# GpSimd's order of work within a step of the state-space scan, in a four-stage kernel on one core

### Which function is being tuned?

```python
step: h = h * dA_t[:, :, None, None] + dtx_t[..., None] * B_t[:, :, None, :]
      y_t = jnp.einsum('bhpn,bhn->bhp', h, C_t)
y = jnp.swapaxes(ys, 0, 1) + D[None, None, :, None] * xh
y = y.reshape(batch, L, D_INNER) * jax.nn.silu(z)
return residual + jnp.einsum('bli,di->bld', y, out_proj_w)
```

### What was edited?

In GpSimd's list `gate` and `low_weights` stand ahead of `masked`, and `low_weights` ahead of `gate`. For the last expert alone (step 15) `low_weights` stays at the end of the step. `low_weights_of` wraps the piece so that it runs for the named experts only; inside the hardware loop, where the step is a register, the first entry always runs and the second never does. No operation is added or taken away, and no wait is changed.

```diff
@@ -1820,6 +1820,14 @@
                 nc.gpsimd.tensor_tensor(c.ewl[:, bass.ds(e, 1), :], ew[:, pp, :].unsqueeze(1),
                                         c.ewh[:, bass.ds(e, 1), :], ALU.subtract).then_inc(ew_split, 1)
 
+            def low_weights_of(experts):
+
+                def piece(r, q):
+                    if not isinstance(r, int) or 2 * r + q in experts:
+                        if isinstance(r, int) or K - 1 not in experts:
+                            low_weights(r, q)
+                return piece
+
             def slots_copies():
                 pool.wait_ge(seh_ready, 2)
                 chain(pool, copied, nc.gpsimd.tensor_copy(c.seZ[:, :], c.seh[:, :]), 1)
@@ -1829,8 +1837,9 @@
 
             nc.gpsimd.memset(xs[:, 0, :, :, 0:HALO], 0.0).then_inc(zeroed, 1)
             nc.gpsimd.memset(st[:, :, :, :], 0.0).then_inc(zeroed, 1)
-            periods(pool, ((weigh, 0), (fade, 0), (once(K - 1, slots_copies), 0), (decays, 2), (masked, 1), (gate, 0),
-                           (low_weights, 0)), K)
+            periods(pool, ((weigh, 0), (fade, 0), (once(K - 1, slots_copies), 0), (decays, 2),
+                           (low_weights_of(range(K - 1)), 0), (gate, 0), (masked, 1),
+                           (low_weights_of(range(K - 1, K)), 0)), K)
             pool.wait_ge(pr_ready, K)
             pool.wait_ge(st_step, K)
             pool.wait_ge(gt_ready, K)
```

### What did one profiled run look like?

One profiled execution on the slowest core, in us unless ns is written; L12 is line 12 of the kernel. 1 busy time (PEld: TensorE's weight loads), 2 busy tenths in 40 slices (PEclk: granted clock), 3 DMA queues, 4 the chain that ended last, 5 costly groups with the idle time before them and its releaser, 6 DMA issues. The chain is left out here.

```text
span 890.1 us, 18512 instructions
## 1 busy us (share of the span) xinstructions
PE 824.4 (93%) x6101; PEld 558.3 (63%) x6101; DVE 643.0 (72%) x1548; ACT 624.0 (70%) x1374; POOL 420.6 (47%) x343
## 2 busy tenths in 40 slices
PE   6689999998889999899999999998889999989998
PEld 6567777776565445766666566664565444856665
DVE  5667777676776664788885699999676655677874
ACT  2788777774757676888887555452766767888887
POOL 3268888886532221422221789887442222422222
PEclk8899999999999999999999999999899999999999
DMA  6101111110000000000000000000000000000000
GB/s 157 36 12 44 36 35 35 35 35 19 1 1 1 1 1 1 2 1 1 1 1 1 1 1 0 0 0 1 1 1 1 1 1 0 3 7 20 25 23 27
DMA packets 22240, 12.79 MB, mean 14 GB/s; under 512 B 3300, under 2 KB 22168, under 8 KB 22168
## 3 DMA queue, kind: packets, MB, share of 16 engines
q1 hardware_dynamic: 17608, 10.28, 4.1%
q10 hardware_dynamic: 4560, 1.58, 0.8%
HBM read 9.76 MB, written 2.10 MB: 13 GB/s over the span
## 5 line engine op out<-in xcount | busy, mean ns | idle before, releaser
L1087 POOL TENSOR_TENSOR moe_el<-moe_e,moe_eh 128x512 f16<-128x512 f32 x42 | 48.6, 1157 | 172.4 <-ACT moe_e L1026 168.3
L621 POOL TENSOR_TENSOR moe_el<-moe_e,moe_eh 128x512 f16<-128x512 f32 x42 | 48.6, 1158 | 158.4 <-ACT moe_e L605 158.4
L930 DVE TENSOR_REDUCE moe_mx<-moe_M 128x1 f32<-128x512 f32 x128 | 83.2, 685 | 35.8 <-PE moe_M L784 35.7
L602 ACT ACTIVATE moe_eh<-moe_L,sc 128x512 f16<-128x512 f32 x128 | 88.0, 688 | 26.7 <-PE moe_L L482 25.6
L1023 ACT ACTIVATE moe_eh<-moe_L 128x512 f16<-128x512 f32 x128 | 76.2, 596 | 33.3 <-PE moe_L L772 33.3
L549 DVE TENSOR_REDUCE moe_comb_mx<-moe_M 128x1 f32<-128x512 f32 x112 | 75.6, 684 | 13.9 <-PE moe_M L457 13.9
L951 DVE TENSOR_TENSOR moe_el<-moe_L,moe_eh 128x512 f16<-128x512 f32 x86 | 58.5, 684 | 32.3 <-ACT moe_L L1029 32.1
L2104 PE MATMUL att_CUM<-att_kv,upto 128*128 128x360 f32 (+1 forms) x192 | 78.3, 503 | 1.8 <-POOL att_kv L2190 0.7
L537 DVE TENSOR_TENSOR moe_el<-moe_L,moe_eh 128x512 f16<-128x512 f32 x86 | 59.1, 688 | 28.5 <-ACT moe_L L609 28.3
L2190 POOL TENSOR_TENSOR att_kv<-att_qk,att_vx 128x1152 f32<-128x1152 f32 x32 | 69.6, 2174 | 20.1 <-DVE att_qk L2217 17.9
L609 ACT ACTIVATE moe_L<-moe_L,sc 128x512 f32<-128x512 f32 x86 | 56.9, 662 | 2.8
(11 more groups left out here) (373 smaller groups left out, 2575.9 us busy)
## 6 DMA issues: line engine op xcount, KB each, us to landing
ssm_ew<-in_Wg SPq DMA_DIRECT2D x16, 128.0 KB, 2.1
ssm_ew<-in_Wu SPq DMA_DIRECT2D x16, 128.0 KB, 2.2
ssm_ew<-in_Wd SPq DMA_DIRECT2D x16, 128.0 KB, 2.3
out<-x_res SPq DMA_DIRECT2D x16, 128.0 KB, 2.0
x_res<-in_x_dram ACTq DMA_DIRECT2D x4, 256.0 KB, 6.4
x_res<-in_x_dram SPq DMA_DIRECT2D x4, 256.0 KB, 5.7
se_nat<-in_slot_embeds ACTq DMA_DIRECT2D x1, 512.0 KB, 11.4
front_wp_nat<-in_in_proj_w SPq DMA_DIRECT2D x1, 384.0 KB, 9.2
```

What stands on the lines that cost most here:

```text
L602: nc.scalar.activation(self.eh[:, r, :], bank[:, :], ACT.Exp, bias=c.sc[:, k:k + 1]).then_inc(self.exp_hi, 1)
L930: last = nc.vector.tensor_reduce(mx[:, j, c4:c4 + 1], MB[i % 2][:, :], AX.X, ALU.max).then_inc(maxed, 1)
```

### What were the times without the change?

| what | value |
|---|---|
| time, median of 3 runs (lowest to highest) | 891.25 us (890.0 to 891.33) |
| time of the profiled execution | 891.81 us |
| its span | 890.1 us |
| granted TensorE clock, mean over the span | 0.981 |
| scan's GpSimd work | from 43 to 218 us of the span |
| busy over the whole span | PE 93%, PEld 63%, DVE 72%, ACT 70%, POOL 47% |
| one GpSimd operation of each piece, us, at 188 to 199 us of the span | weigh 1.06, fade 1.05, decays 1.91, masked 2.37, gate 1.27, low_weights 1.65 |

### Faster or slower?

Faster: a run takes 1.0% less time than it did.

The changed kernel takes 881.45 us (median of 4 runs, 881.25 to 882.78), against 891.29 us before (890.0 to 891.35): 9.84 us less, a ratio of 0.990 with a 95% interval of 0.9884 to 0.9916. The profiled execution took 881.25 us with a span of 879.5 us, 10.6 us under the 890.1 us of before, at a mean granted clock of 0.983 (0.981 before). The profiled execution of before took 891.81 us, 0.5 us above its median, so the spans differ by more than the medians do.

What follows compares the result with a forecast made beforehand. It took TensorE, 9.97 us busy of a 10.43 us scan step, as the bound once its gate wait goes. 13 to 14 steps times 0.46 us give 6.2 us, 891.25 to 885.0; predicted 885.2 us, range 883.2 to 888.3.

Steps and rivals of the forecast that it cites:

- the gate would start as soon as gd was there: GpSimd, scan step: gate starts at about 195.45, ends at about 196.7, 0.85 us sooner than behind the masked product.
- TensorE is the floor once the wait is gone: Scan step: with the gate wait before the output projection gone, the loop closes at TensorE's 9.97 us.
- the wait was worth 0.46 us a step: TensorE before the output projection: removing its wait for gt gains 0.46 us in each of 13 to 14 steps.
- The sum: Whole scan: 13 to 14 steps times 0.46 us, 6.2 us, taking 891.25 to 885.0 us.
- 13 to 14 steps gain alike: Scan: 13 to 14 steps gain 0.46 us each; first and last give nothing, since other waits rule there.
- the product, 2.7 us later: GpSimd's masked product (L1789) ends at about 199.1; its reader L1614 could start at 199.85, leaving 0.75 us slack.
- The way to slower: Scan: newly overlapping operations stretch or gd slips, L1614 waits for pr; 0.5 us a step, about 898 us; slower 0.05.
- the other way short of the sum: Scan: a second loop just below 10.43 us (taps, gm, copy of B, projections) takes half the gain, 888 us.
- the lower parts only fill idle time: GpSimd, scan step: lower parts of the weights fill idle time after the decays; the last step's stays put.
- the 6.2 us forecast: Scan: total gain forecast from 13 to 14 steps at 0.46 us each.

### Why was the prediction right in its mechanism and too small in its size?

The main cause of the 9.84 us: in nearly every step of the scan (14 of 16) TensorE stood before the output projection until GpSimd had made the gate (gt, the product that the output projection reads), which sat behind a 2.37 us product in GpSimd's list though its input had been there for 0.9 us. With the gate ahead the step went from 10.43 us to 9.70 us, and 7.36 of the scan's 8.79 us come from the ten steps from 4 to 14, which all run at this pace. With only the gate moved the step was 9.70 us as well; with only the lower parts of the expert weights moved it stayed at 10.43 us; and with 1.08 us of matmuls put into the place of the wait, both orders gave 10.78 us.

Point by point:

- That the gate would start as soon as gd was there and end 0.85 us sooner: right. Afterwards it starts 0.08 us after gd and ends 1.36 us after it instead of 2.18, 0.82 us sooner; gt is ready 0.05 us before the output projection's weights load and 0.26 us before its matmuls start.
- That TensorE is the floor once the wait is gone: right from step 4 to 14. The same added matmuls cost 0.34 us a step in the old order and their full 1.08 us in the new one.
- That the wait was worth 0.46 us a step, and TensorE's floor 9.97 us: wrong, and this is the step that failed. The sum took the recorded busy time, 9.97 of 10.43 us, for the time that TensorE needs. The record of the block ahead of the wait is 1.03 us long, while the same form lets its successor start after 0.86 us when nothing holds it up; 0.17 us of the wait lay under it. Another 0.11 us followed in the output projection itself, 1.00 us from start to start when its weights (gt) came late and 0.89 us when they did not. So the wait cost 0.74 us a step, and ten steps at 0.74 us instead of 0.46 us are 2.8 us more. The trace of before had what was needed for the 0.63 us: another block of the same form, the product of xw with the copy of B (L1622), let its successor start 0.86 us after it, not 1.03. It did not have the 0.11 us: the one projection that found its gate there was followed by another wait. The scan's gain alone already puts the time out of the range: 891.25 less 8.79 us is 882.5 us, below the end at 883.2.
- The Trainium skill, "Perfetto Trace Analysis", section "Tensor Engine Instruction (MATMUL, LD_WEIGHTS)", says that the profiler estimates the end of a matmul and that "the TE profile time is a model, not a measurement". The traces agree: one form is recorded as 1.03 us whether its successor comes 0.86 or 1.49 us later, and the busy time of a step fell from 9.97 to 9.70 us with no matmul taken away.
- That 13 to 14 steps gain alike and the first and the last nothing: only roughly. The ten from 4 to 14 gained 0.74 us each and the one from 3 to 4 0.64 us, but those from 1 to 2 and from 2 to 3 only 0.17 and 0.19 us. Step 0 to 1 gained 0.65 us, and step 14 to 15 nothing. The two that gained little take 10.14 us after the change, and the trace shows what stands in them, here from 73.83 to 83.97 us:

```profile
74.37 1.69 ACT L1752 ACTIVATE se_nat<-se_nat,ssm_se_mean,ssm_se_scale 128x128 f32<-128x128 f32 x4
...
76.58 0.69 DVE L1917 SCALAR_TENSOR_TENSOR ssm_xg<-ssm_th,ssm_XB 128x512 f32<-128x512 f32 x1 [0.63 <-ACT ssm_th L1696]
...
77.92 0.42 PEld L1631 LDWEIGHTS ssm_YB<-ident,ssm_y 128*128 128x128 f32 x4 [0.24 <-DVE ssm_y L1933]
...
78.75 0.27 PE L72 MATMUL ssm_CB<-ssm_xT,wph 128*128 128x256 f16 x1 [0.17 <-ACT ssm_bt L1711]
```

  ScalarE normalises slot embeddings for the next stage ahead of the tanh that VectorE waits for, and TensorE then waits for y and for the copy of B. From start to start these two places cost 0.12 and 0.30 us more than in a later step, 0.42 of the 0.44 us by which the step is longer than 9.70. No run took that ScalarE work away.
- That the product, 2.7 us later, would keep 0.75 us of slack: the product did no harm, but the slack was overstated. In the step shown it ends at 180.41 us; the weights of its reader, the product of the step itself, load from 180.54 us, where 0.24 us of waiting is shown against it, and its matmuls start at 180.96 us. They started 1.71 us after the block ahead of them, against 1.72 us before, so they were not held up by more than the trace can tell.
- The way to slower (operations that newly overlap stretch, 898 us): did not happen. The product took 2.37 us in both kernels, the gate 1.27 and 1.28 us. Nor did the other way short of the sum, a second loop just below 10.43 us that would take half of the gain: the step went down to TensorE's 9.70 us.
- That the lower parts only fill idle time: right inside the step, incomplete at the end. With the gate alone ahead the kernel took 884.53 us. There ScalarE waited 1.63 us for the load of an expert's weights, which starts only when a lower part is done, and step 14 to 15 took 11.73 us instead of 9.99. Moving the lower parts forward starts that load earlier, and so avoids a loss of 1.74 us that the prediction did not see.
- Outside the scan the profile gained 1.8 us that no term foresaw. 0.66 us lie ahead of the first changed operation. 1.13 us lie in the opening of the next stage, which ran at a granted clock of 1.00 instead of 0.93 and 0.78. These are busy us of PE, PEld, DVE, ACT and POOL, the granted clock and the DMA share, before:

```profile
220.15:226.00 5.85, 3.46 (x25) 2.84 (x26) 4.28 (x20) 5.80 (x12) 1.17 (x4) 0.93 0.01 3
226.00:232.00 6.00, 5.84 (x30) 3.36 (x28) 3.73 (x6) 5.86 (x15) 5.76 (x7) 0.78 0.00 0
```

and the same stretches, 9.45 us earlier, after:

```profile
210.70:216.55 5.85, 3.47 (x28) 2.76 (x28) 4.28 (x20) 5.80 (x12) 1.18 (x4) 1.00 0.01 3
216.55:222.55 6.00, 5.25 (x30) 2.28 (x28) 4.77 (x8) 6.00 (x16) 5.76 (x7) 1.00 0.00 0
```

  In the profiles of the four other changed kernels (the gate alone moved, the lower parts alone moved, and either order with the added matmuls) the second stretch ran at 0.75 to 0.85, and this opening took 17.93 to 18.13 us, as it had before (18.14); only the full change shows no dip and 17.01 us. Whether it avoids the dip or had luck stays open. Three of its four executions lie within 0.24 us of each other, and the fourth is 1.5 us above the profiled one. Without these two pieces the profiled span would have fallen by 8.8 us, still 2.6 us more than the 6.2 us forecast.

### What carries over to other kernels?

A wait of TensorE is measured from start to start, not from the recorded end: find the same form of block where it runs without a wait, in the same trace, and subtract. When another engine's list holds a short operation that TensorE waits for behind a long one whose reader has slack, put the short one first, and look at the slack again at the shorter step, since the other engines' idle time shrinks with it. An operation that also frees a buffer for a load has a second deadline, the load's.

### What did the runs show of the hardware that was not expected?

- Four f32 matmul records of 128x256 are drawn as 1.03 us and cost 0.86 us; TensorE's recorded busy time per step was 9.97 us with the wait and 9.70 us without it, for the same work.
- A block of eight 128x128 f32 matmuls took 1.00 us from start to start when its weight loads had waited for their data and began together with the first matmul, and 0.89 us when they began 0.21 us ahead of it. The longer one is found after a stall of 0.63 us and also, in the scan's last step, with no idle time shown ahead of the matmuls.
- The granted clock fell at the end of the scan in one run and not in another whose scan was the same in form. With only the lower parts moved, the last output projection took 1.83 us from start to start instead of 1.00 us, about what the lower of the clock's two levels (1.2 against 2.4 GHz) would make of it; the clock was 0.50 from 217 to 219 us. What TensorE did before it was the same list of blocks as in the kernel before, where the clock stayed at 1.00, but with a wait for y of 0.99 us instead of 0.39 us ahead of it. Whether that wait brought the fall was not tried.
- The two f16 copies of 128x1024 on VectorE near the scan's end (seD) took 1.65 us before, 1.88 us after, 2.26 us with only the lower parts moved and 1.58 to 1.76 us in the other three kernels, while GpSimd's copy and fills ran beside them at other moments. The cause was not isolated.
